# The last norm of the expert tiles, spread over ScalarE, VectorE and GpSimd

**Trace summary.** One profiled execution on the slowest core, in us unless ns is written; L12 is line 12 of the kernel. 1 busy time (PEld: TensorE's weight loads), 2 busy tenths in 40 slices (PEclk: granted clock), 3 DMA queues, 4 the chain that ended last, 5 costly groups with the idle time before them and its releaser, 6 DMA issues.

```text
span 308.3 us, 7442 instructions
## 1 busy us (share of the span) xinstructions
PE 250.3 (81%) x2399; PEld 175.5 (57%) x2399; DVE 232.5 (75%) x615; ACT 191.6 (62%) x420; POOL 178.2 (58%) x381
## 2 busy tenths in 40 slices
PE   6859459687866968987899999899989996988950
PEld 6645237455544647654365555555555795977940
DVE  5846877988898799875347497759987888768880
ACT  6363896996999698864647665565546444443410
POOL 4554775655667566784484157565252174766575
PEclk9966998997999799999999999799999998899995
DMA  4799990000000000000000000010024355566500
GB/s 137 204 331 334 335 250 0 0 2 1 1 0 3 0 0 3 0 0 2 3 2 3 2 0 2 20 55 0 2 71 124 86 160 153 170 184 195 152 26 23
DMA packets 22012, 23.38 MB, mean 76 GB/s; under 512 B 1841, under 2 KB 18638, under 8 KB 21974
## 3 DMA queue, kind: packets, MB, share of 16 engines
q1 hardware_dynamic: 20598, 19.72, 22.3%
q0 software_dynamic: 1376, 3.18, 2.9%
HBM read 10.80 MB, written 12.29 MB: 75 GB/s over the span
## 4 chain that ended last, share of the span: by engine, by line
PE 39%; DVE 27%; POOL 14%; issue 9%; DMA 3%; ACT 3%; SPq 3%; DVEq 1%; POOLq 1%; ACTq 0%
PE scores L896 7%; PE bank L947 6%; POOL ln_tmp L502 5%; DVE pair_st L1431 4%; PE bank L718 4%; DVE early L1425 3%; DVE mneg L1539 3%; PE bank L1067 3%; DMA late<-sorted_rows 2%; PE scores L1052 2%; PE scores L766 2%; DVE early L1443 2%; PE scores L912 2%; DVE sums L1547 2%; PE scores L753 2%
## 5 line engine op out<-in xcount | busy, mean ns | idle before, releaser
L1539 DVE TENSOR_REDUCE mneg<-scores 128x8 bf16<-128x1024 f32 x32 | 38.9, 1220 | 26.8 <-PE scores L896 26.7
L1261 ACT ACTIVATE probs<-scores 128x1024 f32<-128x1024 f32 x32 | 33.0, 1031 | 31.3 <-PE scores L916 31.3
L1425 DVE TENSOR_TENSOR_SCAN early<-a_both,bank 128x512 f32<-128x512 f32 x32 | 38.6, 1210 | 2.4 <-issue 1.8
L477 POOL TENSOR_SCALAR a_both<-early 128x508 f32<-128x508 f32 x32 | 19.6, 612 | 27.4 <-ACT early L1144 24.0
L631 POOL DMA_INDIRECT sorted_rows<-pay,place x16 | 16.1, 1007 | 20.6 <-DVE place L1598 16.8
L766 PE MATMUL scores<-ident,early 128*128 128x128 f32 x64 | 16.4, 318 | 14.2 <-DVE early L1443 14.2
L1413 DVE SCALAR_TENSOR_TENSOR bank<-early,scores 128x512 f32<-128x512 f32 x28 | 19.3, 688 | 10.7 <-ACT scores L1146 9.8
L502 POOL TENSOR_TENSOR ln_tmp<-ln_tmp,minus_half 128x8 f32<-128x8 f32 x16 | 26.4, 1648 | 1.3
L718 PE MATMUL bank<-ident,early 128*128 128x128 f32 x136 | 22.9, 296 | 3.6 <-ACT early L1187 3.2
L1144 ACT ACTIVATE early<-scores,gate_wT 128x512 f32<-128x512 f32 x28 | 19.8, 709 | 8.2 <-PE scores L748 4.0
L1335 ACT ACTIVATE h_fwd<-scores,b_at 128x128 f32<-128x128 f32 x47 | 14.2, 364 | 16.7 <-PE scores L1052 16.7
(11 more groups left out here) (256 smaller groups left out, 722.4 us busy)
## 6 DMA issues: line engine op xcount, KB each, us to landing
sorted_rows<-blank SPq DMA_DIRECT2D x1, 8710.0 KB, 32.0
w_of<-in_L_ffn_W_dram SPq DMA_DIRECT2D x19, 256.0 KB, 2.8
late<-sorted_rows SPq DMA_DIRECT2D x15, 130.0 KB, 2.6
x_rows<-in_x_dram SPq DMA_DIRECT2D x4, 256.0 KB, 3.0
w_s<-in_L_ffn_W_dram SPq DMA_DIRECT2D x4, 256.0 KB, 4.1
x_rows<-sorted_rows SPq DMA_DIRECT2D x4, 130.0 KB
ctx_rows<-in_ctx_dram SPq DMA_DIRECT2D x1, 256.0 KB, 3.2
ctx_rows<-in_L_ffn_b_dram SPq DMA_DIRECT2D x1, 256.0 KB, 32.0
```

Source lines behind the costliest of these rows:

```text
L477: pool.tensor_scalar(a_buf[d][:, (k // 2) % 2, :, keep], tiles(keep_buf[:, i, :])[:, :, keep], CLAMP_HI, CLAMP_LO, ALU.min, ALU.max).then_ ...
L1261: act.activation(probs[:, n % 2, :, :].rearrange("p (i h j) q -> p h i j q", i=2, j=4)[:, h], exp_banks, ACT.Exp, scale=SCALE).then_inc(s[ ...
L1425: dve.tensor_tensor_scan(out_s, a, b, 0.0, ALU.mult, ALU.add).then_inc(s["s_ready"], 1)
L1539: dve.tensor_reduce(mneg[:, n % 2, h::2, 0:4], high_banks if max_at(n, h) else low_banks, AX.X, ALU.max, negate=True).then_inc(s["mx_r"], 1)
```

**Old kernel.**

| | before |
|---|---|
| median of 3 runs | 312.46 us (310.31 to 312.93) |
| the profiled execution's own time | 309.99 us |
| its span | 308.3 us |
| busy PE / DVE / ACT / POOL, share of the span | 81% / 75% / 62% / 58% |
| window 280 to 290 us, busy of 10: PE / DVE / ACT / POOL | 8.94 / 7.81 / 4.34 / 6.23 us |
| window 290 to 300 us, the same | 6.88 / 8.68 / 2.42 / 6.81 us |
| granted clock of PE in 260 to 270, and in 270 to 300 us | 0.83, and 1.00 |

**Task.**

```python
x = _layer_norm(src + attn, ln1_g, ln1_b)
keys = (x @ router_w + router_b)[..., 0]
expert_idx = jnp.remainder(jnp.floor(keys).astype(jnp.int32), N_EXPERTS)
ff_out = jnp.zeros_like(x)
for e in range(N_EXPERTS):
    h = jax.nn.relu(x @ W1[e] + b1[e])
    y = h @ W2[e] + b2[e]
    ff_out = ff_out + jnp.where((expert_idx == e)[..., None], y, 0.0)
return _layer_norm(x + ff_out, ln2_g, ln2_b)   # (v - mean) / sqrt(var + 1e-5) * g + b
```

**Change tried.** ACT takes the square root of variance plus epsilon, tile by tile (`root`). DVE takes its reciprocal and centres the tile (`finished`). ACT multiplies by the reciprocal (`scaled`). POOL adds the skip rows (`add_skip`) and stores them (`put`). The new pieces of ACT stand in its loop behind the relu, for the tiles i-2 and i-1. On POOL the skip addition of tile 0 stands before the last scatter, and the others before their stores. DVE's last three tiles are in another order. The core of the diff:

```diff
@@ -683,14 +684,11 @@
             scatter_rows(2)
             coefficients(7, 1)
 
-            def spread(p):
-
-                pool.wait_ge(s["acc_r"], min(2 * p + 2, NS))
-                wait(pool, "acc_rs_r", p)
-                pool.tensor_scalar(acc_var[:, :], acc_mv[:, p % 4, :, 1], EPS, 1.0, ALU.add, ALU.mult).then_inc(s["acc_p"], 1)
-                pool.wait_ge(s["acc_p"], p + 1)
-                wait(pool, "o_r", 2 * p - 6)
-                pool.tensor_tensor(acc_rs[:, p % 4, :], acc_var[:, :], minus_half[:, 0:2], ALU.pow).then_inc(s["acc_rs_r"], 1)
+            def add_skip(i):
+
+                pool.wait_ge(s["acc_n"], i + 1)
+                rows = sorted_tile(i)
+                pool.tensor_tensor(rows[:, 0:P], acc[:, i % 4, :], rows[:, P:2 * P], ALU.add).then_inc(s["o_r"], 1)
 
             def put(i):
                 pool.wait_ge(s["o_r"], i + 1)
@@ -699,17 +697,12 @@
                                         bass.IndirectOffsetOnAxis(rows[:, 2 * P:2 * P + 1].bitcast(U32), 0),
                                         rows[:, 0:P], None, bounds_check=NT * P - 1, oob_is_err=False).then_inc(s["out_done"], 16)
 
-            for p in range(PAIRS_OF_TILES):
-                if p == 1:
-                    scatter_rows(NG - 1)
-                spread(p)
-                if p == 1:
-                    put(0)
-                if p >= 1:
-                    put(2 * p - 1)
-                    put(2 * p)
-            if NS % 2 == 0:
-                put(NS - 1)
+            add_skip(0)
+            scatter_rows(NG - 1)
+            for i in range(NS):
+                if i:
+                    add_skip(i)
+                put(i)
 
 
         @block.tensor
@@ -1336,6 +1329,19 @@
                                           bias=b1_cols[:, bass.ds(at + c, 1)])
                 last.then_inc(s["relu_act"], 1)
 
+            def root(i):
+
+                act.wait_ge(s["acc_r"], i + 1)
+                act.activation(acc_sd[:, i % 4:i % 4 + 1], acc_mv[:, i // 2 % 4, i % 2, 1:2], ACT.Sqrt,
+                               bias=eps_col[:, :]).then_inc(s["acc_sd_r"], 1)
+
+            def scaled(i):
+
+                act.wait_ge(s["acc_c"], 2 * (i + 1))
+                act.activation(acc[:, i % 4, :], acc[:, i % 4, :], ACT.Identity,
+                               scale=acc_sd[:, i % 4:i % 4 + 1]).then_inc(s["acc_n"], 1)
+
+            act.wait_ge(s["eps_r"], 1)
             exp_half(NT - 2, 1)
             choose(0)
             tile_cols(0)
@@ -1358,8 +1364,15 @@
                         last = act.activation(pay[:, TPC * (NG - 1) + t, 0:P], r1[:, t, :], ACT.Identity,
                                               scale=norm_co[:, 1, 0, t:t + 1], bias=norm_co[:, 1, 1, t:t + 1])
                     last.then_inc(s["xh1_r"], 1)
+                if i >= 2:
+                    scaled(i - 2)
+                if i >= 1:
+                    root(i - 1)
                 if i + 2 < NS:
                     choose(i + 2)
+            scaled(NS - 2)
+            root(NS - 1)
+            scaled(NS - 1)
 
 
         @block.vector
@@ -1719,19 +1732,18 @@
 
                 at = chosen.pop(i)
                 dve.wait_ge(s["y_p"], i + 1)
+                wait(dve, "o_r", i - 3)
                 ch.then(dve.tensor_tensor(acc[:, i % 4, :], bank[(7, 4)[i % 2]][:, 0:P], b2_bc[:, bass.ds(at, P)], ALU.add))
                 ch.then(dve.bn_stats(acc_st[:, i % 4, :], acc[:, i % 4, :]))
                 dve.bn_aggr(acc_mv[:, i // 2 % 4, i % 2, :], acc_st[:, i % 4, :]).then_inc(s["acc_r"], 1)
 
             def finished(ch, i):
 
-                dve.wait_ge(s["acc_rs_r"], i // 2 + 1)
-                rows = sorted_tile(i)
-                ch.then(dve.scalar_tensor_tensor(out=acc[:, i % 4, :], in0=acc[:, i % 4, :],
-                                                 scalar=acc_mv[:, i // 2 % 4, i % 2, 0:1], in1=g2_bc[:, :],
-                                                 op0=ALU.subtract, op1=ALU.mult))
-                dve.scalar_tensor_tensor(out=rows[:, 0:P], in0=acc[:, i % 4, :], scalar=acc_rs[:, i // 2 % 4, i % 2:i % 2 + 1],
-                                         in1=rows[:, P:2 * P], op0=ALU.mult, op1=ALU.add).then_inc(s["o_r"], 1)
+                dve.wait_ge(s["acc_sd_r"], i + 1)
+                dve.reciprocal(acc_sd[:, i % 4:i % 4 + 1], acc_sd[:, i % 4:i % 4 + 1]).then_inc(s["acc_c"], 1)
+                dve.scalar_tensor_tensor(out=acc[:, i % 4, :], in0=acc[:, i % 4, :],
+                                         scalar=acc_mv[:, i // 2 % 4, i % 2, 0:1], in1=g2_bc[:, :],
+                                         op0=ALU.subtract, op1=ALU.mult).then_inc(s["acc_c"], 1)
 
             dve.wait_ge(s["b2_in"], 16)
             dve.wait_ge(s["b1_r"], 1)
@@ -1763,7 +1775,7 @@
             gathered(ch, 3)
             finished(ch, 0)
             finished(ch, 1)
-            for i in range(4, NS + 2):
+            for i in range(4, NS):
                 if i + 1 in first_slot[:-1]:
                     dve.wait_ge(s["steer_r"], phase_of(i + 1) + 1)
                     choose(i + 1)
@@ -1771,10 +1783,14 @@
                     relu(i + 1)
                 if i + 2 < NS and i + 2 not in first_slot:
                     choose(i + 2)
-                if 0 <= i < NS:
+                if 0 <= i < NS - 1:
                     gathered(ch, i)
-                if 0 <= i - 2:
+                if 0 <= i - 2 < NS - 1:
                     finished(ch, i - 2)
+                if i == NS - 1:
+                    finished(ch, i - 1)
+                    gathered(ch, i)
+                    finished(ch, i)
 
 
 # ---- launch: one core; inputs and outputs as the reference has them ----
```

More of the change, by code:

```diff
@@ L142, in build @@
         neg_gamma, neg_beta = sb("neg_gamma", [P, 1]), sb("neg_beta", [P, 1])
+        eps_col = sb("eps_col", [P, 1])
         neg_g1 = sb("neg_g1", [P, 1])
@@ L194, in phase_of @@
             return sum(at <= i for at in first_slot[1:])
-        PAIRS_OF_TILES = (NS + 1) // 2
         MOST = max(n for _, n in PHASES)
@@ L246, in build @@
         acc_mv = space[:, 1048:1064].rearrange("p (k i c) -> p k i c", k=4, i=2)
-        acc_var, acc_rs = space[:, 1064:1066], space[:, 1066:1074].rearrange("p (k i) -> p k i", k=4)
+        acc_sd = space[:, 1064:1068]
         names = """x_in0 x_in1 x_in2 x_in3 ctx_in vec_in fw_in fb_in rw_in attw_in bc_in b2_in w2_in out_done
@@ L256, in build @@
         blank_r blanked consts cum_r rank_p place_r scattered0 scattered1 scattered2 scattered3 steer_r
-        xsT_p xs_r hid_p relu_act relu_dve b1_r y_p acc_r acc_p acc_rs_r o_r dve2""".split()
+        xsT_p xs_r hid_p relu_act relu_dve b1_r y_p acc_r acc_sd_r o_r eps_r acc_c acc_n dve2""".split()
         s = {n: sem(n) for n in names}
@@ L464, in _ @@
             pool.memset(minus_half[:, :], -0.5)
+            pool.memset(eps_col[:, :], EPS).then_inc(s["eps_r"], 1)
             pool.memset(a_buf[0][:, :, :, 0:1], 0.0).then_inc(s["pool_init"], 1)
```

**After the run.** The kernel now needs 4.6% more time.

| | before | after |
|---|---|---|
| median | 311.45 us (4 runs, 310.31 to 312.93) | 326.08 us (4 runs, 323.59 to 327.83) |
| ratio to before | | 1.0461, 95% interval 1.0371 to 1.0551 |
| the profiled execution: time and span | 309.99 and 308.3 us | 327.83 and 326.1 us |

What follows compares the result with a forecast made beforehand. The prediction took the expert stage, its path shared by PE and DVE, to end the kernel. Start +4, rhythm +1 to +2 and tail -0.3 made about +5 us: 317.5 us, range 314 to 321.

Steps and rivals of the forecast that it cites:

- Direction and mechanism: Expert stage: scaling of tile i-2 waits for DVE ahead of the copy of i+3; slower by over 1%: chance 0.72.
- The start: Start of the expert stage: relu of tile 4 stands behind scaling of tile 0, output from about 261.2 to 265.5; +4 us.
- The scatter: Last scatter on POOL, at 259.83 us, also waits for the skip addition of tile 0, until about 264.2 us.
- The rhythm: Later tiles: ScalarE's queue gives 2.5 us a tile against 2.07; counted as +1 to +2 us in all.
- The loop itself: Late tiles: 2.8 us until first matmuls of i+3 can start, plus two matmul groups of 1.06: 5.0 us for two tiles.
- The discount: Later tiles: rhythm held to +1 to +2 us, since several already took over 2.07 us waiting for loads.
- The tail: From 297.9 us to the last store at 304.12, 6.2 us before: nearly unchanged, -0.3, as steps alternate between two engines.
- The strongest way to the other side: Expert stage: waits fall into idle time left by loads, DVE's relief and per-tile tail return 2 us; ends at 310.5 us.

**Why the time rose, and where the prediction was wrong.**

The main cause is the place of the new pieces in ScalarE's queue. Each tile needs two groups of matmuls on PE, the first from ScalarE's copy of the tile, the second from the relu of the first. ScalarE works in program order, and its scaling of tile i-2 stood in front of the copy of tile i+3 and waited for VectorE, which centres i-2 only after PE has finished tile i. With the last scatter put back ahead of the first skip addition the kernel took 325.24 us; with that and each scaling one iteration later in ScalarE's queue it took 314.57 us. That is 10.7 us, where the whole change had cost 14.6 (the ratio to before fell from 1.0463 to 1.016, two thirds of the loss). From tile 3 to the end of tile 18 PE waited 14.1 us for ScalarE after the change, and 1.8 us before it.

Point by point:

- **Direction and mechanism.** The prediction said slower, by this wait in ScalarE's queue. That was right. It forecast 317.5 us (314 to 321) and the kernel took 326.08, outside the range and nearly three times the forecast loss.
- **The start, forecast +4 us.** The relu of tile 4 was to wait for the scaling of tile 0, and PE's second matmuls of tile 4 to move by 4.3 us. Counted from those of tile 3 they moved by 4.6 us, of which 0.7 us are tile 3's own, which ran at the lower clock (1.82 us against 1.15) before the wait began. With only the scaling of tile 0 moved, behind the relu of tile 4, the kernel took 323.14 instead of 326.08 us, and this stretch 3.09 instead of 6.91.
- **The scatter, forecast to wait along with it.** It did, from 259.83 to 266.82 us (2.4 of these 7.0 us the trace was already late ahead of it), and cost nothing that can be measured: with it put back alone the ratio to before was 1.0463, against 1.0461, and tiles 4 to 9 took 17.47 us, against 17.43.
- **The rhythm, forecast +1 to +2 us. This is the step that failed.** From tile 4 to the end of tile 18 the stage took 45.58 instead of 36.74 us, +8.8. The term was mis-sized in three places.
  - The loop itself. The prediction had 2.8 us from the end of one tile's second matmuls to the first matmuls that wait for it, and so 5.0 us for two tiles; measured were 3.60 (298.30 to 301.90 us) and 5.74. The copy ended at 300.89 us, 2.59 us after the end of those second matmuls, and so no later than forecast. Without a price was what stands in PE's queue between the copy and the first matmuls: the turn of the next tile, which waits for the copy and started at 301.03 us, and a load into a register, of the number that picks the tile's expert. The sequencer's rows of the trace show this load starting at 301.0 us, at the turn, and its last piece ending at 301.6. Where the turn had nothing to wait for, the load ran from 297.3 to 298.0 us, under the matmuls before it, and the first matmuls followed the turn within 0.15 us.
  - The discount. 0.43 us a tile over the 14 tiles from 4 to 18 would be 6 us; the prediction cut this to 1 to 2 us by the argument that tiles late for their loads would hide it. Where a phase starts, with tile 5 and with tile 9, tiles had been late before, and the loss was not hidden there: from tile 4 to tile 6 it was 9.10 instead of 6.94 us, and from tile 8 to tile 10 9.30 instead of 6.12. The stretch from tile 12 to tile 16, which ran in the full loop, lost 3.0 us (11.43 against 8.42).
  - PE's clock. After an idle time of 1.58 us the first matmuls of tile 11 ran at the lower level and took 2.05 us. With only the scatter put back they took 1.13 us, after an idle time of 1.47. From tile 9 to the end of tile 18 the stage took 28.15 us with this fall of the clock and 26.51 us without it, both with only the scatter put back and with only the scaling of tile 0 moved; so about 1.6 us hang on it; why it fell in one and not in the other stays open.
- **The tail, forecast -0.3 us.** It rose by 2.0 us, which is a second step that missed. The prediction followed the chain of root, centring and scaling, and took no price for what the skip addition does to GpSimd: 0.47 us for it, then 0.79 us until the store that needs it, then 0.99 us, 2.28 us a tile against tiles that arrive faster at the end. With the next tile's addition put before each store the wait fell to 0.17 us, and the kernel to 323.62 us, with a tail of 6.75 instead of 8.23 us (ratio 1.0389 against 1.0461; the intervals overlap, so the size rests on the traces).
- **The strongest way to the other side** was that the waits would fall into idle time and VectorE's relief would pay. With each scaling an iteration later, the scatter put back and the next skip addition ahead of each store, the kernel took 311.75 us, ratio 1.0049 (0.999 to 1.0108). Even then the division of the norm brings nothing that can be measured: in 286 to 292 us of that trace PE is busy all the time and does a tile in 2.01 us, and it did so before the change too (284 to 290 us, second matmuls at 284.41, 286.42, 288.42 and 290.43).

The rows of PE's queue for the register load show both cases, first where the turn had nothing to wait for and then where it had to (duration in ns three times over, start in us):

```profile
L1067 PEldq TENSOR_LOAD <-steer x1: 399/399/399, 297.3 to 297.3; - x1
...
L1067 PEldq TENSOR_LOAD <-steer x1: 297/297/297, 301.0 to 301.0; - x1
L1067 PEldq FUSED_REGOPS  x1: 151/151/151, 301.4 to 301.4; - x1
L1067 PEldq SEQ_ASSERT  x1: 18/18/18, 301.6 to 301.6; - x1
```

Of the 0.87 us from the turn at 301.03 to the first matmuls at 301.90, this load takes up the time to about 301.6 us. PE's next weight load began at 301.87; the quarter of a microsecond between stays open. The profile puts part of the gap down to the relu before it, but the program waits there only for the relu of an earlier tile.

**What to carry to other kernels.**

Moving work to an engine with idle time is free only if its operands are there when its turn comes. Write down, for each instruction placed in an in-order queue, what the next critical instruction behind it will then wait for; a piece that depends on the newest result of a loop belongs one iteration later. Follow such a loop through every engine and back, with the instructions that stand between in program order, and count it from the first tile on. If the engine that issues the stores has a backlog, put other work between the instruction that writes the data and the store.

**What the runs showed of the hardware.**

- **A result, then GpSimd's indirect store of it.** After the change the store started 0.79 to 0.81 us after the end of GpSimd's own addition that it waited for. Before the change, with VectorE writing the rows, it was as long wherever the store was already waiting: VectorE's instruction ended at 277.51, 282.07 and 287.07 us, and the stores started at 278.31, 282.87 and 287.87. With nothing to wait for, a store or scatter followed GpSimd's instruction before it after 0.17 to 0.31 us. So the gap belongs to the wait and not to the engine that wrote the data.
- **Table load.** The first root brought a table load of 1.28 us on ScalarE (at 254.97), and the root itself began at 256.27. From tile 0's second matmuls to tile 3's it is 9.37 us before the change (249.46 to 258.83) and 9.34 us after it (251.88 to 261.22), so the load was not on the path. The Trainium skill, page "ScalarE: Activation LUTs", section "What ACT_TABLE_LOAD costs", gives about 1283 ns for the load, which this trace agrees with, and about 1380 ns more for a drain. This trace doesn't show that second part, and the measurement decides: the load began 0.01 us after the end of the relu before it, and the root followed it within 0.02 us.
- **Clock.** The levels are 1.2 and 2.4 GHz. The granted clock fell near 261 us in both kernels. Before the change it was 0.58 and 0.57 in 260 to 262 and 262 to 264 us, and 1.00 from 264; PE had been busy for 0.65 us of 256 to 258 and for 2.00 of 262 to 264. After the change it was 0.50 from 262 to 270 us, which holds the wait of 4.4 us, and 1.00 from 272; PE had been busy for 0.45 us of 258 to 260 and all of 268 to 272. The second matmuls of tile 4 took 1.92 us in both kernels, against 1.06 in the late tiles: the change didn't bring the low clock there, it made it last longer.
- **PE's queue.** Of the turns with a tile's first matmuls right behind them, one that PE had to wait for was followed by the matmuls after 0.87 to 1.03 us, one that it had not after 0.11 to 0.21 us. The Trainium skill, page "Advanced Engine Details and Errata", section "Sequencer and Instruction Queues", says that engine instructions can be read and queued while a control instruction executes. The trace agrees where the turn had nothing to wait for: the register load for the next matmuls ran from 297.3 to 298.0 us, under matmuls that ended at 298.30. Where the turn waited until 301.03 us, the load began only at 301.0, so a wait in PE's queue held up the register load behind it too.
